# Decoder layer: quantised weight blocks placed differently over the projections, their scales kept on chip, and the output stage's queries stored from another queue

## The chip, the cores and the metric

The kernel runs on one core of a Trainium2 chip, as one launch. The metric is the device time of one execution in microseconds. Before the change the median of 3 runs is 2457.3 us (2450.29 to 2460.09).

## The reference

A pre-norm decoder layer on x of shape (16, 112, 1024), all in float32:

```python
x = x + attn(layernorm(x))                 # 32 heads, ALiBi, causal
x = x + xattn(layernorm(x), ctx, mask)     # ctx (16, 375, 1024), 8 groups of keys and values
x = x + ffn(layernorm(x))
# attn: qkv = clip(x @ w_qkv.T, -8, 8); q, k = layer_norm(q)*w+b, layer_norm(k)*w+b
# ffn:  down(silu(gate(x)) * up(x)), 2752 wide, each a linear layer with
#       fake_quant on both sides: s = max(|t|)/127 per row; round(t/s)*s
```

The weights of the feed-forward layer come as float32. They have to be divided by a scale for each row of outputs (its largest absolute value over 127), rounded to whole numbers, and turned so that the contracted dimension lies on the partitions.

## The kernel before

The 1792 tokens are 14 tiles of 128. Five stages follow each other, each a block of its own with a barrier at its end: the projections (`projections_block`), self-attention with the keys and values of the context, the output stage (`output_block`: self-attention's output projection, the sum, the norm, and the queries of cross-attention), cross-attention, and the feed-forward layer. Products of float32 precision are made of three passes, high x high, rest x high and high x rest, where high is the operand rounded to the format of TensorE's fast float32 pass and rest what is left.

The projections have 42 slots: slot g is tile g % 14 of projection g // 14 (q, k, v). In a slot TensorE does 48 matmuls of 128x512 (lines 138 to 140). In the q third it also turns the next tile of the normalised x (line 792); the turned tile is stored to DRAM (`x_T`, line 633) and read again in the k and v thirds (line 600). ScalarE makes the high part of x (lines 669 and 672), GpSimd the rest (line 713) and, for q and k, the gain and the shift. VectorE measures and normalises x and the results (lines 735 to 744), and clips (line 758). The k weights are split in slots 2 to 10, the v weights in slots 15 to 23. SP issues the loads and stores of each slot in the order of the code; after its wait for the split of tile g+1 come the load of tile g+3 and the load of the block of slot g+1 (line 334).

Beside that work the class `Integers` quantises 30 blocks of the feed-forward weights, one to a slot in the list `slots`: 22 "inner" blocks (gate and up rows together, 128 x 2048 float32, 1024 KB, turned in 16 pieces) and then 8 "outer" blocks (down matrix, 128 x 2816, 1408 KB, turned in 22 pieces). A block goes through: load; in its slot VectorE's maximum (line 346), scale (348) and reciprocal (350), ScalarE's store of the scale to DRAM (357) and its rounding (365); a slot later VectorE's conversion to bf16 (377); two slots later TensorE's turning (390), ScalarE's copy out of PSUM (403) and its store (410, 512 or 704 KB). The scale of a block is one number for each partition (two for an inner block), so its store writes 128 or 256 pieces of 4 bytes. On ScalarE the rounding of slot g comes ahead of the high part of x of slot g+2. The slots are 3, 5, 7, 9, 11, 13; then 14 to 27 without 18 and 23; then 28 to 39.

In the output stage a tile's order on TensorE is: the projection of the next tile (into one accumulator, freed when VectorE has added x), the turning of the last tile's queries, this tile's queries, the turning of the next normalised tile. All turnings need an identity matrix, which SP loads first in the stage (line 1259). The finished queries of a tile (`qT`, one buffer) are stored by GpSimd (line 1294), one or two DMAs a tile, 28 in all. The stage ends with a barrier of all engines. In its last iteration SP issues the first loads of the cross-attention stage.

## Time and profile before

| | |
|---|---|
| profiled execution | 2470.58 us, span 2468.8 us |
| TensorE busy | 2313.3 us (94% of the span) |
| VectorE / ScalarE / GpSimd busy | 1490.2 / 1172.6 / 905.4 us |
| mean granted TensorE clock | 0.974 of full speed |
| projections | until about 589 us; TensorE resumes at 591 |
| output stage | about 1090 to 1450 us |
| DMA traffic | 350.70 MB, mean 142 GB/s |
| stores from ScalarE's queue (q10) | 11600 packets, 17.86 MB |

The page gives the busy time of each engine; the view of windows gives it for a stretch, with the granted clock, the busy share of the 16 DMA engines and their rate; the timeline lists instructions in order of time with the idle time before them and what ended it. A row begins with its start and its duration in us.

### The profile page before, as it was taken

The numbers are of one execution on the slowest core, as the hardware profiler recorded it, in microseconds if no ns is written. First come the engines' busy times: TensorE is split into PE (matmuls) and PEld (weight loads), VectorE is DVE, ScalarE is ACT, GpSimd is POOL, SyncE is SP. The second block draws the span as 40 slices with busy tenths as digits, with TensorE's granted clock in tenths as the row PEclk, the third lists the DMA queues.
The fourth block names the chain that finished last, engine by engine and source line by source line (L and its number), as shares of the span: only waits on it lengthen the run. The fifth ranks groups of instructions, "written<-read, shape, count | busy, mean of one in ns | idle before, by whom it ended". The sixth has DMA issues, their size and how long they took to land. (4 is left out here: it accounts for less than half of the span.)

```text
span 2468.8 us, 43025 instructions
## 1 busy us (share of the span) xinstructions
PE 2313.3 (94%) x15596; PEld 1766.1 (72%) x15596; DVE 1490.2 (60%) x3724; ACT 1172.6 (47%) x3107; POOL 905.4 (37%) x918
## 2 busy tenths in 40 slices
PE   7999999777999999989999978999999978999998
PEld 6877777666888888867888857888788844444444
DVE  6976874344555566544332249888988835555554
ACT  3433433343555555552111159888988832222221
POOL 3556663111333333310101137656665612222221
PEclk9999999889999999999999979999999989999999
DMA  6878879996444444463434365445545372111110
GB/s 231 215 194 206 217 212 180 202 229 207 131 151 153 153 152 150 134 224 95 128 99 115 100 154 153 111 125 133 158 107 138 92 283 101 44 43 43 43 43 35
DMA packets 149810, 350.70 MB, mean 142 GB/s; under 512 B 35344, under 2 KB 83216, under 8 KB 146416
## 3 DMA queue, kind: packets, MB, share of 16 engines
q1 hardware_dynamic: 134032, 315.41, 44.0%
q10 hardware_dynamic: 11600, 17.86, 3.1%
q0 software_dynamic: 3968, 14.68, 2.7%
q8 instruction: 126, 2.06, 0.4%
q14 instruction: 84, 0.69, 0.1%
HBM read 235.04 MB, written 112.86 MB: 141 GB/s over the span
## 5 line engine op out<-in xcount | busy, mean ns | idle before, releaser
L1621 ACT ACTIVATE x_prob<-x_prob,x_least 112x375 f32<-112x375 f32 x512 | 309.4, 607 | 45.3 <-DVE x_least L1702 44.0
L138 PE MATMUL a_acc<-a_w_high,a_x_high 128*128 128x512 f32 x672 | 274.3, 408 | 30.4 <-POOL a_x_rest L713 24.0
L1702 DVE CUSTOM_DVE_ANT_0 x_prob<-x_score,x_hide 112x375 f32<-112x375 f32 x512 | 272.7, 543 | 41.9 <-issue 38.4
L1828 PEld LDWEIGHTS x_turned_p<-x_ident,x_prob 112*125 112x125 f32 x1536 | 244.3, 191 | 53.2 <-issue 9.1
L140 PE MATMUL a_acc<-a_w_high,a_x_rest 128*128 128x512 f32 x672 | 267.6, 398 | 0.0
L945 ACT ACTIVATE s_prob<-s_biased,s_least 112x112 f32<-112x112 f32 x512 | 193.2, 379 | 156.3 <-DVE s_least L1052 154.0
L139 PE MATMUL a_acc<-a_w_rest,a_x_high 128*128 128x512 f32 x672 | 267.3, 398 | 0.0
L1828 PE MATMUL x_turned_p<-x_ident,x_prob 112*125 112x112 f32 x1536 | 253.1, 274 | 13.3 <-ACT x_probT L1615 7.1
L1010 POOL TENSOR_TENSOR s_scaled<-s_prob,s_inverse 112x448 f32<-112x448 f32 x128 | 136.5, 1067 | 306.9 <-PE s_turned_p L1135 254.4
L2111 POOL TENSOR_TENSOR f_h<-f_gated,f_upped 128x512 f32<-128x512 f32 x84 | 99.0, 1179 | 364.3 <-ACT f_gated L2093 362.9
L1810 PE MATMUL x_score<-x_k,x_q 96*112 96x376 f32 x512 | 213.5, 421 | 14.0 <-PEq L2181 11.7
L1684 POOL TENSOR_SCALAR x_prob<-x_prob,x_inverse 112x375 f32<-112x375 f32 x384 | 224.4, 602 | 0.0
L1682 POOL TENSOR_TENSOR x_prob<-x_prob,x_inverse 112x375 f32<-112x375 f32 x128 | 110.7, 865 | 202.1 <-DVE x_inverse L1707 202.1
L138 PEld LDWEIGHTS a_acc<-a_w_high,a_x_high 128*128 128x128 f32 x672 | 130.0, 193 | 60.3 <-POOL a_x_rest L713 27.8
L365 ACT ACTIVATE i_raw<-i_raw,a_round_up,i_most 128x1024 f32<-128x1024 f32 (+1 forms) x52 | 74.2, 1468 | 176.6 <-DVE i_most L350 171.4
L2093 ACT ACTIVATE f_gated<-f_gated,f_x_scale 128x512 f32<-128x512 f32 x84 | 57.6, 686 | 205.8 <-DVE f_gated L2142 205.8
L713 POOL TENSOR_TENSOR a_x_rest<-a_xin,a_x_high 128x1024 fp32r<-128x1024 f32 x28 | 78.4, 2800 | 202.4 <-ACT a_x_high L672 202.4
L1294 POOL DMA_DIRECT2D cross_q<-c_qT_parts x28 | 31.8, 1173 | 326.7 <-DVE c_qT_parts L1366 326.7
L140 PEld LDWEIGHTS a_acc<-a_w_high,a_x_rest 128*128 128x128 f32 x672 | 129.5, 193 | 28.5
L139 PEld LDWEIGHTS a_acc<-a_w_rest,a_x_high 128*128 128x128 f32 x672 | 130.3, 194 | 25.8
L1047 DVE TENSOR_TENSOR s_biased<-s_score,s_bias 112x448 f32<-112x448 f32 x128 | 79.4, 621 | 106.1 <-PE s_score L1127 104.7
L2142 DVE TENSOR_TENSOR f_gated<-f_gate_acc,f_gate_scale 128x512 f32<-128x512 f32 x84 | 54.2, 645 | 146.8 <-PE f_up_acc L2051 146.8
(174 smaller groups left out, 5867.4 us busy)
## 6 DMA issues: line engine op xcount, KB each, us to landing
s_ctx<-in_ctxT SPq DMA_DIRECT2D x16, 1504.0 KB, 6.6
i_raw<-in_w_inner SPq DMA_DIRECT2D x22, 1024.0 KB, 11.6
x_q<-cross_q SPq DMA_DIRECT2D x96, 224.0 KB, 5.1
x_k<-cross_kT SPq DMA_DIRECT2D x96, 188.0 KB, 3.3
a_xin<-x_T SPq DMA_DIRECT2D x28, 512.0 KB, 7.9
cross_kT<-s_k2T SPq DMA_DIRECT2D x16, 752.0 KB
ffn_gate_up<-i_result ACTq DMA_DIRECT2D x22, 512.0 KB, 8.5
i_raw<-in_w_down SPq DMA_DIRECT2D x8, 1408.0 KB, 19.1
```

The source lines that it names most:

```text
L138: pe.matmul(out, a[0], b[0], start=first, stop=False)
L139: pe.matmul(out, a[0], b[1], start=False, stop=False)
L140: return pe.matmul(out, a[1], b[0], start=False, stop=last)
L945: act.activation(prob[u.i][:, j, :], biased[u.i][:, j, :], ACT.Exp, bias=least[u.i][:, j:j + 1], scale=-1.0, accum_out=total[u.i][:, j:j + ...
L1010: pool.tensor_tensor(scaled[u.i][:, :, :], prob[u.i][:, :, :], inverse[u.i][:, :].rearrange("p (q o) -> p q o", o=1).to_broadcast([S, QUAD ...
L1621: act.activation(tile, tile, ACT.Exp, bias=least[u % RING][:, j:j + 1], scale=-1.0, accum_out=total[u % RING][:, j:j + 1]).then_inc(exp_do ...
L1682: pool.tensor_tensor(tile[:, 0, :], tile[:, 0, :], factor[:, 0:1].to_broadcast([S, S2]), ALU.mult).then_inc(scale_done, 1)
L1684: pool.tensor_scalar(tile[:, j, :], tile[:, j, :], factor[:, j:j + 1], 1.0, ALU.mult, ALU.mult).then_inc(scale_done, 1)
L1702: dve.tensor_tensor_reduce(out=prob[u % RING][:, j, :], in0=score[h % SCORES][0:S, 0:S2], in1=hide[:, :], scale=-SCALE, scalar=-NEG, op0=A ...
L1810: pe.matmul(score[h % SCORES][0:S, 0:S2P], q_in[n % 2][:, j, h % HALF_HEADS // QUADS, :], k_in[n % 2][:, j, :], start=True, stop=True).the ...
L1828: ins = pe.transpose(turned_p[bank][0:SC, c, 0:S], prob[u % RING][:, j, c * SC:(c + 1) * SC], ident[0:S, 0:S])
L2111: pool.tensor_tensor(h[:, chunk(c)], gated[u.i][:, 0:sizes[c] * P], upped[u.i][:, 0:sizes[c] * P], ALU.mult).then_inc(h_done[u], 1)
```

## The change

The scales of all 30 blocks are written into one tile in SBUF of 52 columns. In the last slot TensorE turns that tile, ScalarE copies it and stores it to DRAM in one DMA; the 30 single stores go. The list of slots changes: 9 blocks in the q third, 13 in the k third, and the 8 outer ones in slots 28, 29, 31, 32, 34, 35, 37 and 38. In the output stage TensorE projects tiles 0 and 1 before it waits for the identity and turns tile 0, and SP stores the queries of tile t-2 in its iteration of tile t, with the last two after the loop; GpSimd has no work left there.

```diff
--- before.py
+++ after.py
@@ -268,7 +268,7 @@
 
     def __init__(self, sem):
         self.rows_stored = [sem(f"a_stored{i}") for i in range(2)]
-        self.scale_stored = [sem(f"i_scale_stored{i}") for i in range(2)]
+        self.scales_stored = sem("i_scales_stored")
         self.blocks_stored = sem("i_stored")
         self.att_stored = Signal(sem, "s_att_stored", dma=True)
         self.kv_stored = Signal(sem, "s_kv_stored", per=2, dma=True)
@@ -277,8 +277,8 @@
     def wait_projections(self, sp, blocks):
         for i in range(2):
             sp.wait_ge(self.rows_stored[i], 16 * (3 * TILES // 2))
-            sp.wait_ge(self.scale_stored[i], 16 * len(range(i, blocks, 2)))
         sp.wait_ge(self.blocks_stored, 16 * blocks)
+        sp.wait_ge(self.scales_stored, 16)
 
     def wait_self(self, sp):
         for i in range(2):
@@ -305,10 +305,12 @@
         self.raw = [mem(f"i_raw{i}", [P, most * P], F32) for i in range(2)]
         self.whole = mem("i_whole", [P, most, P], BF16)
         self.result = mem("i_result", [P, most, P], BF16)
-        self.most = [mem(f"i_most{i}", [P, 3, wide], F32) for i in range(2)]
+        self.most = [mem(f"i_most{i}", [P, 2, wide], F32) for i in range(2)]
+        self.scales = mem("i_scales", [P, 2 * ROWS + KC], F32)
+        self.scales_sb = mem("i_scales_turned", [2 * ROWS + KC, P], F32)
         self.turned = psum("i_turned", [P, 2 * KC, P], BF16)
         self.loaded = [sem(f"i_loaded{i}") for i in range(2)]
-        self.scale_stored = late.scale_stored
+        self.scales_turned, self.scales_copied, self.scales_stored = sem("i_scales_turned"), sem("i_scales_copied"), late.scales_stored
         self.most_done, self.scale_done, self.inverse_done = sem("i_most_done"), sem("i_scale_done"), sem("i_inverse_done")
         self.round_done, self.whole_done = sem("i_round_done"), sem("i_whole_done")
         self.turn_done, self.taken, self.stored = sem("i_turn_done"), sem("i_taken"), late.blocks_stored
@@ -332,6 +334,13 @@
 
                 sp.wait_ge(self.whole_done, u - 1)
             sp.dma_start(raw, kind["src"](row)).then_inc(self.loaded[u % 2], 16)
+
+    def scale(self, u):
+
+        kind, row, _ = self.of(u)
+        if kind["wide"] == 1:
+            return self.scales[:, 2 * ROWS + row:2 * ROWS + row + 1]
+        return self.scales[:, 0:2 * ROWS].rearrange("p (w r) -> p w r", w=2)[:, :, row:row + 1].rearrange("p w r -> p (w r)")
 
     def find_scale(self, dve, slot):
         u = self.item(slot, 0)
@@ -341,20 +350,22 @@
             dve.wait_ge(self.loaded[u % 2], 16 * (u // 2 + 1))
             if u >= 2:
 
-                dve.wait_ge(self.scale_stored[u % 2], 16 * (u // 2))
                 dve.wait_ge(self.round_done, u - 1)
             dve.tensor_reduce(most[:, 0, :], raw, AX.X, ALU.max, apply_absolute_value=True).then_inc(self.most_done, 1)
             dve.wait_ge(self.most_done, u + 1)
-            dve.tensor_scalar(most[:, 1, :], most[:, 0, :], 1.0 / QMAX, QMIN_SCALE, ALU.mult, ALU.max).then_inc(self.scale_done, 1)
+            dve.tensor_scalar(self.scale(u), most[:, 0, :], 1.0 / QMAX, QMIN_SCALE, ALU.mult, ALU.max).then_inc(self.scale_done, 1)
             dve.wait_ge(self.scale_done, u + 1)
-            dve.reciprocal(most[:, 2, :], most[:, 1, :]).then_inc(self.inverse_done, 1)
-
-    def store_scale(self, act, slot):
-        u = self.item(slot, 0)
-        if u is not None:
-            kind, row, _ = self.of(u)
-            act.wait_ge(self.scale_done, u + 1)
-            act.dma_start(kind["scales"](row), self.most[u % 2][:, 1, 0:kind["wide"]], allow_slow_non_contiguous=True).then_inc(self.scale_stored[u % 2], 16)
+            dve.reciprocal(most[:, 1, :], self.scale(u)).then_inc(self.inverse_done, 1)
+
+    def turn_scales(self, pe, turned, ident):
+        pe.wait_ge(self.scale_done, len(self.items))
+        pe.transpose(turned[0:2 * ROWS + KC, 0, :], self.scales[:, :], ident[:, :]).then_inc(self.scales_turned, 1)
+
+    def store_scales(self, act, turned, scale_rows):
+        act.wait_ge(self.scales_turned, 1)
+        act.activation(self.scales_sb[:, :], turned[0:2 * ROWS + KC, 0, :], ACT.Copy).then_inc(self.scales_copied, 1)
+        act.wait_ge(self.scales_copied, 1)
+        act.dma_start(scale_rows, self.scales_sb[:, :]).then_inc(self.scales_stored, 16)
 
     def round(self, act, slot):
         u = self.item(slot, 0)
@@ -362,7 +373,7 @@
             kind, _, raw = self.of(u)
             act.wait_ge(self.inverse_done, u + 1)
             for w in range(kind["wide"]):
-                ins = act.activation(raw[:, w, :], raw[:, w, :], ACT.Identity, bias=self.round_up[:, 0:1], scale=self.most[u % 2][:, 2, w:w + 1])
+                ins = act.activation(raw[:, w, :], raw[:, w, :], ACT.Identity, bias=self.round_up[:, 0:1], scale=self.most[u % 2][:, 1, w:w + 1])
             ins.then_inc(self.round_done, 1)
 
     def make_whole(self, dve, slot):
@@ -532,7 +543,7 @@
         self.load_v(sp, 0)
 
 
-def projections_block(nc, sem, x, weights, gains, shifts, xT, outs, kinds, items, consts, late, following):
+def projections_block(nc, sem, x, weights, gains, shifts, xT, outs, kinds, items, scale_rows, consts, late, following):
 
 
 
@@ -700,8 +711,9 @@
                 chunk = w_chunk(g - 1)
                 if chunk is not None:
                     splits[chunk[0]].round(act, chunk[1], chunk[1] + 1)
-                integers.store_scale(act, g)
                 integers.round(act, g)
+                if g == SLOTS - 1:
+                    integers.store_scales(act, turned, scale_rows)
 
         @block.gpsimd
         def _(pool):
@@ -813,6 +825,8 @@
                         transpose(g + 1)
                     if k in (2, 4):
                         integers.turn(pe, g, k // 2 - 1)
+                    if g == SLOTS - 1 and k == 1:
+                        integers.turn_scales(pe, turned, ident)
                 ins.then_inc(multiplied, 1)
 
 
@@ -1264,6 +1278,12 @@
             def load_x(at):
                 ahead.load_x(sp, at)
 
+            def store_queries(at):
+                sp.wait_ge(result_done[at], result_done.count(at))
+                for b, token, start, size in batches_of(at.t):
+                    sp.dma_start(q_out[b, :, :, token:token + size],
+                                 as32(qT[:, :, :, start:start + size].rearrange("p a m n -> p (a m) n"))).then_inc(out_stored[at], 16)
+
             load_x(At(0, 1))
             split.load(sp, KC)
             late.wait_self(sp)
@@ -1277,23 +1297,18 @@
                 sp.dma_start(x_out[ds(at.t * P, P), :], xsum[at.i][:, :]).then_inc(sum_stored[at], 16)
                 if has_behind(at, 2):
                     load_x(at + 2)
+                if at.t >= 2:
+                    store_queries(at - 2)
                 if last:
 
                     sp.wait_ge(out_stored[at - 3], out_stored.count(at - 3))
                     following.load_first(sp)
 
             straight(sp, TILES, body)
+            store_queries(At(TILES // 2 - 1, 0))
+            store_queries(At(TILES // 2 - 1, 1))
             for i in range(2):
                 sp.wait_ge(sum_stored[At(TILES // 2 - 1, i)], sum_stored.count(At(TILES // 2 - 1, i)))
-
-        @block.gpsimd
-        def _(pool):
-            def body(at, last):
-                pool.wait_ge(result_done[at], result_done.count(at))
-                for b, token, start, size in batches_of(at.t):
-                    pool.dma_start(q_out[b, :, :, token:token + size],
-                                   as32(qT[:, :, :, start:start + size].rearrange("p a m n -> p (a m) n"))).then_inc(out_stored[at], 16)
-            straight(pool, TILES, lambda at, first, last: body(at, last))
 
         @block.scalar
         def _(act):
@@ -1384,8 +1399,6 @@
 
         @block.tensor
         def _(pe):
-            pe.wait_ge(fixed_in, 16)
-
             def multiply(out, lhs, w, split_before=None):
                 for k in range(KC):
                     if split_before is not None:
@@ -1418,10 +1431,12 @@
                 ins.then_inc(turn_done[at], 1)
 
             project(At(0, 0), 0)
+            project(At(0, 1))
+            pe.wait_ge(fixed_in, 16)
             turn(At(0, 0))
 
             def body(at, first, last):
-                if not last:
+                if not first and not last:
                     project(at + 1)
                 if not first:
                     turn_q(at - 1)
@@ -2200,13 +2215,11 @@
 
     scale_rows = scratch("ffn_scale_rows", [2 * ROWS + KC, P])
 
-    inner = dict(src=lambda r: w_inner[:, ds(r, 1), :, :].rearrange("w r p n -> p (w r) n"), dst=lambda r: gate_up[ds(r, 1), :, :].rearrange("r p n -> p (r n)"),
-                 scales=lambda r: scale_rows[0:2 * ROWS, :].rearrange("(w r) p -> p w r", w=2)[:, :, ds(r, 1)].rearrange("p w r -> p (w r)"), wide=2, blocks=KC)
-    outer = dict(src=lambda r: w_down[ds(r, 1), :, :].rearrange("r p n -> p r n"), dst=lambda r: down_rows[ds(r, 1), :, :].rearrange("r p n -> p (r n)"),
-                 scales=lambda r: scale_rows[ds(2 * ROWS + r, 1), :].rearrange("r p -> p r"), wide=1, blocks=ROWS)
+    inner = dict(src=lambda r: w_inner[:, ds(r, 1), :, :].rearrange("w r p n -> p (w r) n"), dst=lambda r: gate_up[ds(r, 1), :, :].rearrange("r p n -> p (r n)"), wide=2, blocks=KC)
+    outer = dict(src=lambda r: w_down[ds(r, 1), :, :].rearrange("r p n -> p r n"), dst=lambda r: down_rows[ds(r, 1), :, :].rearrange("r p n -> p (r n)"), wide=1, blocks=ROWS)
 
     kinds = {"inner": inner, "outer": outer}
-    slots = [3, 5, 7, 9, 11, 13] + [TILES + t for t in range(TILES) if t not in (4, 9)] + [2 * TILES + t for t in range(TILES - 2)]
+    slots = [t for t in range(2, TILES) if t % 3 != 1] + [TILES - 1] + [TILES + t for t in range(TILES) if t != 6] + [2 * TILES + t for t in range(TILES - 2) if t % 3 != 2]
     rows = [("inner", r) for r in range(ROWS)] + [("outer", r) for r in range(KC)]
     items = [(slot, *row) for slot, row in zip(slots, rows)]
     with phase_semaphores(nc) as shared:
@@ -2216,7 +2229,7 @@
         weights = FeedForwardWeights(nc, shared, gate_up, scale_rows)
         cross_ahead = CrossAhead(nc, shared, weights, cross_q, k2T, v2, mask, consts)
         with phase_semaphores(nc) as sem:
-            projections_block(nc, sem, x, (wqT, wkT, wvT), (q_gain, k_gain), (q_shift, k_shift), xT, qkv, kinds, items, consts, late, self_ahead)
+            projections_block(nc, sem, x, (wqT, wkT, wvT), (q_gain, k_gain), (q_shift, k_shift), xT, qkv, kinds, items, scale_rows, consts, late, self_ahead)
         with phase_semaphores(nc) as sem:
             self_attention_block(nc, sem, *qkv, ctxT, attT, k2T, v2, len(items), late, self_ahead, output_ahead)
         with phase_semaphores(nc) as sem:
```

## Rows read from the trace of the kernel before

**Rows 1.** Windows by third; stretch, length, busy us (instructions) per engine, clock, DMA share, GB/s

```profile
17.00:196.00 179.00, 173.61 (x855) 143.42 (x856) 140.51 (x202) 69.72 (x81) 99.38 (x40) 0.99 0.71 200
196.00:371.00 175.00, 167.89 (x851) 136.79 (x850) 126.55 (x152) 71.57 (x69) 111.77 (x42) 0.98 0.83 215
371.00:588.00 217.00, 181.50 (x946) 145.91 (x944) 80.09 (x73) 78.34 (x54) 41.79 (x17) 0.93 0.93 211
```

**Rows 2.** Timeline of TensorE in the first third

```profile
99.61 0.39 PE L139 MATMUL a_acc<-a_w_rest,a_x_high 128*128 128x512 f32 x1
99.84 0.39 PE L140 MATMUL a_acc<-a_w_high,a_x_rest 128*128 128x512 f32 x1
...
109.76 1.07 PE L390 MATMUL i_turned<-a_ident,i_whole 128*128 128x128 bf16 x16
```

**Rows 3.** The page's DMA issues; count, size, median us to landing

```profile
i_raw<-in_w_inner SPq DMA_DIRECT2D x22, 1024.0 KB, 11.6
...
i_raw<-in_w_down SPq DMA_DIRECT2D x8, 1408.0 KB, 19.1
```

**Rows 4.** Timelines of SP, VectorE, ScalarE and GpSimd around the first large block

```profile
421.55 0.50 SPq L334 DMA_DIRECT2D i_raw<-in_w_down  x1
...
444.89 3.09 DVE L346 TENSOR_REDUCE i_most<-i_raw 128x1 f32<-128x2816 f32 x1 [10.51 <-DMA i_raw<-in_w_down]
...
448.58 2.73 ACT L365 ACTIVATE i_raw<-i_raw,a_round_up,i_most 128x2816 f32<-128x2816 f32 x1 [13.88 <-DVE i_most L350]
...
452.34 2.83 POOL L713 TENSOR_TENSOR a_x_rest<-a_xin,a_x_high 128x1024 fp32r<-128x1024 f32 x1 [19.67 <-ACT a_x_high L672]
```

**Rows 5.** The scales' tensor, then the page's queues (packets, MB, share of 16 engines)

```profile
L357 ACTq DMA_DIRECT2D ffn_scale_rows<-i_most x30: 326/370/3227, 66.2 to 555.5; - x30
...
q1 hardware_dynamic: 134032, 315.41, 44.0%
q10 hardware_dynamic: 11600, 17.86, 3.1%
```

**Rows 6.** VectorE in the first third, and its line 348 (ns min/median/max)

```profile
55.50 1.22 DVE L758 TENSOR_SCALAR a_result<-a_acc 128x1024 f32<-128x1024 f32 x1 [3.01 <-PE a_acc L140]
...
69.08 1.21 DVE L758 TENSOR_SCALAR a_result<-a_acc 128x1024 f32<-128x1024 f32 x1
...
L348 DVE TENSOR_SCALAR i_most<-i_most x30: 153/169/2222, 63.9 to 555.4; 128x2 f32<-128x2 f32 x22, 128x1 f32<-128x1 f32 x8
```

**Rows 7.** Timeline of ScalarE, a wait for the store of turned x

```profile
153.55 1.02 ACT L680 ACTIVATE a_xT<-a_turned 128x1024 f32<-128x1024 f32 x1 [5.84 <-DMA x_T<-a_xT]
```

**Rows 8.** Timelines of TensorE and VectorE at the start of the output stage

```profile
1096.02 0.80 PE L138 MATMUL c_acc<-c_wo_high,c_att_high 128*128 128x512 f32 x1 [8.40 <-DMA c_ident<-in_ident]
1113.98 1.09 PE L1417 MATMUL c_turned<-c_ident,c_xn 128*128 128x128 f32 x8 [4.26 <-DVE c_xn L257]
...
1092.56 8.03 DVE L214 TENSOR_TENSOR c_wo_rest<-c_wo_raw,c_wo_high 128x1024 fp32r<-128x1024 f32 x7
...
1113.87 9.17 DVE L214 TENSOR_TENSOR c_w_rest<-c_w_raw,c_w_high 128x1024 fp32r<-128x1024 f32 x8
...
1127.65 1.23 DVE L1354 TENSOR_TENSOR c_sum<-c_acc,c_x 128x1024 f32<-128x1024 f32 x1 [2.35 <-PE c_acc L140]
```

**Rows 9.** Timelines at the ends of the output stage and of self-attention

```profile
1439.41 1.23 DVE L1366 TENSOR_TENSOR c_qT_parts<-c_turned_q,c_qT_parts 128x1024 fp32r<-128x1024 f32 x1 [10.94 <-ACT c_qT_parts L1322]
...
1440.94 2.25 POOL L1294 DMA_DIRECT2D cross_q<-c_qT_parts  x2 [9.93 <-DVE c_qT_parts L1366]
...
1449.99 1.25 PE L1810 MATMUL x_score<-x_k,x_q 96*112 96x376 f32 x3 [11.67 <-PEq L2181]
...
1088.33 0.56 SPq L895 DMA_DIRECT2D self_attT<-s_att  x1
...
1090.24 0.06 DVE L1344 MEMSET c_eps<- 128x1 f32 x1 [1.93 <-PEq L2181]
```

## Prediction

> **What bounds the kernel now.** I read the busy table and the 40 slices first: TensorE is busy 94% of the span, so only its idle time, its slow clock and its own work can be won. I then cut the stage of the projections, which the change touches most, into its three projections (q, k, v) with the view of windows [rows 1]. TensorE is idle 179 - 173.6 = 5.4 us in the first, 175 - 167.9 = 7.1 us in the second and 217 - 181.5 = 35.5 us in the third, where the granted clock is 0.93 and the DMA engines are busy 93% of the time.
>
> What a third should take comes from the timeline. Matmuls follow each other at 99.84 - 99.61 = 0.23 us (0.227 over a longer run), 48 to a slot: 10.9 us. Turning one block of 16 pieces costs TensorE about 1.0 us, one of 22 pieces 22/16 of it, 1.4 us [rows 2]; the first third also turns x, about 0.9 us in each of 13 slots (its slots without a block start 11.8 us apart). A slot is one tile of one projection, and 14 make a third. So the thirds need: q 14 x 10.9 + 12 + 5 blocks x 1.0 = 170; k 152.6 + 11 = 164; v 152.6 + 6 x 1.0 + 8 x 1.4 = 170. The excess is 9 + 11 + 47 = 67 us, and 47 of it is in v, where the eight large blocks of the down matrix sit in eight slots running.
>
> Why v stalls, the timeline shows as a ring. The load of a large block is issued at 421.55 and VectorE's maximum over it starts only at 444.89, having waited for the DMA; ScalarE's rounding waits for that until 448.58, the split of x queued behind it on ScalarE feeds GpSimd at 452.34, and that ends at 455.17, when TensorE resumes after 9.7 us idle [rows 4]. From the maximum to the split's end is 455.17 - 444.89 = 10.3 us, and SP issues the next loads behind that split. So a load's landing plus 10.3 us has to fit between the split that releases it and the split two tiles on: two slots, 24.6 us, when every slot has a block. A large load's median landing is 19.1 us, a small one's 11.6 [rows 3]: 29.4 us doesn't fit, 21.9 does.
>
> **The change part by part.**
>
> *Blocks spread by bytes.* Work stays, places change. Blocks turned in the thirds go from 5, 11, 6+8 large to 7, 13, 2+8 large; TensorE's own work moves by +2, +2 and -4 us. The large blocks now come two in three slots, so every third slot breaks the ring.
> Bytes decide how far the v third can shrink. It now moves 217 us x 211 GB/s = 45.8 MB at 0.93 share, 227 GB/s per unit of share. It loses three small loads (3.1 MB), one large (1.4 MB) and four small stores (2.1 MB): 6.7 MB, 29 us of DMA time. Its busy DMA time becomes 0.93 x 217 - 29 = 173 us, less some 4 us for the scales (below): 169 us. At the same share of 0.93 that is 181 us; TensorE alone needs 152.6 + 2 + 11.4 = 166. I take 181: -36 us. Ends: 169 (all stalls but a few gone, -48) and 217 (nothing).
> The q third gets three more loads and two more stores, 4.2 MB: 15 us of DMA time at 200/0.71 = 282 GB/s, share (127 + 15)/186 = 0.76, below what k bears now. VectorE is nearer its limit: an iteration that finds a scale ran 69.08 - 55.50 = 13.6 us [rows 6] with nothing idle at its end, and the new pairs of neighbouring slots add a 1.22 us conversion to it: about 14.8, then about 10 for the one after, 13.6 before: 38.4 us per three slots, against TensorE's 3 x 11.8 + 2 = 37.4. That is 1 us a triple for three triples; I take 4 us with later tiles of x. With the turns, q +6 (ends +2 and +20). The k third gets one large load and two stores more, 9 us of DMA time at a share that stays near 0.85: +3 (ends +2 and +8).
> Sum of the stage: -36 + 6 + 3 = -27 us.
>
> *Scales kept and stored in one piece.* Gone are 30 small stores from ScalarE's queue [rows 5], 22 of 256 and 8 of 128 four-byte pieces: 6656 of that queue's 11,600 packets. The queue's 17.86 MB at the rate of SP's queue (44.0% for 315.41 MB) would be 2.5% of the engines' time, it takes 3.1%; the rest, 0.6% of 2469, is 15 us, 0.5 us a store (ends 0 and 2.5). Beside TensorE it is worth only what the v third saves (4 us, in the sum). Each issue, 0.37 us on ScalarE, was in the ring too: below 0.4 us a block. VectorE's wait for an older scale goes; none of its idle time in the trace ends on such a store. Added are one transposition, one copy and one store of 26 KB, in the last slot, ahead of its last ten matmul pairs: 0.2 us on TensorE.
>
> *Output stage, its start.* TensorE waits 8.40 us for the identity and begins at 1096.02. Without that wait it needs the first rest of the weights: VectorE starts these at 1092.56, seven in 8.03 us, so the first is there by 1093.7: -2.3 us. Then today TensorE is idle 4.26 us for the normalised tile, turns it at 1113.98 and projects tile 1 [rows 8]. New order: projection 0 takes 1109.7 - 1096.0 = 13.7 us and ends at 1107.4; projection 1 waits 1.2 us for the sum to free the accumulator, and takes 10.9 to 1119.6; the turn takes 1.0. Next are the queries of tile 0, which want the split tile. VectorE does it behind eight rests of 9.17 us: normalised at 1111.6, rests to 1120.8, the tile's other rest and the split (1.2 each) to 1123.2. Today the queries start when projection 1 ends, at 1127.6. Gain 4.4 us (ends 2.3 and 6.5). What is late next is that split.
>
> *Output stage, its end.* GpSimd issues the last queries from 1440.94, 2.25 us, and TensorE's first matmul of the next stage is at 1449.99, 6.8 us after GpSimd ended. At the end of self-attention, where SP stores last (1088.33 for 0.56 us), the next stage begins at 1090.24, 1.35 us after [rows 9]. I read the difference as the barrier waiting for GpSimd's DMAs. From SP's queue: queries split at 1440.64, two issues of 0.45 us, 1.35 us: 1442.9. Gain 7 us (ends 0 and 7.5).
> SP gets 28 issues, each behind a wait for the split queries of two tiles before. Behind it on SP stand the next tile's loads, which wait some 20 us for a projection anyway. The exception is the last iteration: the cross stage's first loads come out about 4.5 us later, still 25 us before that stage starts; hidden. If that cover went, it would cost at most those 4.5 us.
> The Trainium skill says the opposite of my 7 us: in "DMA: Bandwidth & Descriptors", section "Issuing engines are not separate DMA queues", issuing from several engines only saves the issuing sequencer's time. By that rule rival D holds. The two ends of stages in rows 9 speak against it but don't decide it, since GpSimd issues nothing at any other stage's end.
>
> *Sum.* -27 - 4.4 - 7 = -38 us on the profiled execution of 2470.6 us: 2432. That one is 13.3 us above the median of the three runs, 2457.3. Carried over: **2420 us**.
>
> **The rivals.**
> A. *The DMA engines bound the whole stage.* The thirds move 200, 215 and 211 GB/s: nearly one rate. If that is all they give for this mix, spreading wins nothing and only the 11 us of the output stage stay: 2446. For it: the equal rates. Against: share 0.71 in the first third, so it isn't full.
> B. *The v third falls to TensorE's own work*: 166 + 3 = 169 us instead of 181, -12 more: 2408. For it: 19.1 us to landing is a figure of the crowded third. Against: a share of 1.0 would be wanted.
> C. *The first two thirds choke, and the kernel is slower.* ScalarE's copy of turned x waits for the store of the tile before; at 153.55 it waited 5.8 us [rows 7], and TensorE idled 4 us right behind it. The loads are denser there now. If that wait and VectorE's lateness cost 5 us in the slots 3 to 27, half of them, 12 x 5 = 60 us are added: 2480. It decides from about 3 us a slot, which eats the 38. VectorE has its own path to it: the tiny scale operation took 153 ns at its shortest and 2222 ns at its longest [rows 6], so it gets held up.
> The Trainium skill gives that a cause: "SBUF — State Buffer", section "SBUF: two separate sides", has VectorE and GpSimd share one port pair as an exclusive lock. The spread of the same instruction agrees; by the rule each of the three added blocks in q costs up to 2 us more, 6 in all, within the upper end given for q.
> D. *The stage end gains only its issue time.* If the 6.8 us behind GpSimd are the barrier's own and stay, only the shorter issue is won, 1443.2 - 1441.5 = 1.7 us, 5 less than forecast: 2425. For it: no row shows the barrier waiting for a DMA. Against: 6.8 us beside 1.35.
>
> **How the numbers follow.** Chances: forecast 0.56, A 0.17, B 0.10, C 0.06, D 0.11. Bounds of the unknown costs: stage of the projections from -43 to 0 without C; output stage from -4 to -14. Leaving the farthest fifth out gives 2402 to 2449. A measurement of this kernel tells about 0.5%, 12 us, from no change: faster means below 2445. Faster: forecast, B and D and near half of A, less what falls short in the forecast's tail: 0.83. Same: most of the rest of A, 0.12. Slower: C but for its mild half, and what else: 0.05.
>
> **What would show it.** Right: windows of the changed trace give about 185, 178 and 181 us for the thirds, TensorE idle under 15 us in the last; no wait of TensorE for the identity; first matmul of the output stage 2 us earlier relative to the first rest; the gap between the last turned queries and the first score 4 to 5 us instead of 11.7. Wrong: a v third above 200 us with its share at 0.93 or more (A); waits of ScalarE for the x store above 40 us in sum, or VectorE without idle time in the first third (C); the gap at the end still 9 us or more (D).

## The result

The changed kernel takes **2399.7 us** (median of 4 runs, 2398.22 to 2401.10) against 2456.7 us (2450.29 to 2460.09) for the kernel before, run beside it: a ratio of 0.9771, 95% interval [0.9752, 0.9791]. The forecast was 2420 us in a range of 2402 to 2449. The direction was right; the time lies 20 us under the forecast and 2.3 us under the range. Its profiled execution took 2400.39 us, with a span of 2398.6.

The two kernels differ in more than their medians. The one before scatters: in the five later sessions (chips 4, 14 and 15) its medians were 2445.3, 2441.7, 2443.0, 2444.0 and 2440.6 us, single runs between 2433 and 2459. The changed one gave 2398.8 us beside the first of these and 2398.5 us beside the third. So the change is worth 44 to 57 us, depending on the session, and the profile of before (2470.6 us) shows one of its long executions. Differences read off that profile are therefore too large (70.2 us against 57.0, 46.5 and 44.4), and what the edits are worth is taken from medians below.

The windows of the changed kernel, the columns as in [rows 1] (the last one ends at 520 us, 2 us before the stage's last matmul does):

```profile
17.00:196.00 179.00, 178.47 (x925) 148.00 (x926) 151.27 (x222) 82.18 (x93) 102.96 (x41) 1.00 0.66 231
196.00:371.00 175.00, 175.00 (x924) 144.22 (x923) 139.61 (x163) 86.41 (x78) 123.28 (x46) 1.00 0.68 248
...
371.00:520.00 149.00, 149.00 (x797) 121.85 (x796) 50.69 (x41) 54.04 (x36) 32.42 (x12) 1.00 0.66 227
```

TensorE is busy to within 0.6 us in all three, and its granted clock in the v third, 0.93 before, is 1.00: of the 47 us of excess there, 35.5 were idle time and the rest, 181.5 - 170 = 11.5 us by the prediction's sum of the work, was work done more slowly. Each third measured from its first matmul to that of the next, the last one to the end of its last matmul, they took 179.1, 174.8 and 216.8 us before, and take 172.9, 165.4 and 166.1 us now: 66 us less, of the 70.2 us that lie between the two profiled executions. And look at the last two columns. Before, 200, 215 and 211 GB/s kept the DMA engines busy 0.71, 0.83 and 0.93 of the time: 282, 259 and 227 GB/s per unit of share. Now it is 350, 365 and 344. The same bytes (35.8 + 37.6 + 45.8 = 119 MB before, 41.3 + 43.4 + 33.8 = 118.5 MB after) took 127 + 145 + 202 = 474 us of DMA time (share times length) and now take 118 + 119 + 98 = 335.

The landings say it too. These are the page's DMA issues after, for the two rows of [rows 3], whose medians were 11.6 and 19.1 us; the longest of the 30 landings is 10.2 us now and was 26.4:

```profile
i_raw<-in_w_inner SPq DMA_DIRECT2D x22, 1024.0 KB, 8.0
...
i_raw<-in_w_down SPq DMA_DIRECT2D x8, 1408.0 KB, 7.9
```

and the ring of [rows 4] has come apart: in the timelines of SP, GpSimd and VectorE after, a large block is loaded at 431.56, and VectorE begins its maximum at 442.61 without having waited for it; the split on GpSimd begins before that.

```profile
431.56 0.43 SPq L336 DMA_DIRECT2D i_raw<-in_w_down  x1
...
441.29 3.67 POOL L725 TENSOR_TENSOR a_x_rest<-a_xin,a_x_high 128x1024 fp32r<-128x1024 f32 x1 [10.11 <-ACT a_x_high L683]
...
442.61 3.08 DVE L354 TENSOR_REDUCE i_most<-i_raw 128x1 f32<-128x2816 f32 x1
```

The output stage gained little. Its first matmul is no longer held by the identity, the identity's wait being replaced by one for the first rest of the weights; TensorE then waits for the sum and, before the queries of tile 0, for the split tile, in the places that the prediction named:

```profile
1028.04 0.76 PE L138 MATMUL c_acc<-c_wo_high,c_att_high 128*128 128x512 f32 x1 [6.31 <-DVE c_wo_rest L214]
1043.52 0.47 PE L138 MATMUL c_acc<-c_wo_high,c_att_high 128*128 128x512 f32 x1 [1.41 <-DVE c_sum L1369]
1054.50 1.04 PE L1430 MATMUL c_turned<-c_ident,c_xn 128*128 128x128 f32 x8
1057.91 0.64 PE L138 MATMUL c_acc<-c_w_high,c_x_parts 128*128 128x512 f32 x1 [2.37 <-DVE c_x_parts L1377]
```

Its end, to be held against [rows 9] (SP, ScalarE, VectorE, TensorE):

```profile
1359.43 9.84 SPq L1284 DMA_DIRECT2D cross_q<-c_qT_parts  x2
...
1374.34 1.02 ACT L1337 ACTIVATE c_qT_parts<-c_turned_q 128x1024 fp32r<-128x1024 f32 x1 [5.01 <-DMA cross_q<-c_qT_parts]
...
1375.40 1.23 DVE L1381 TENSOR_TENSOR c_qT_parts<-c_turned_q,c_qT_parts 128x1024 fp32r<-128x1024 f32 x1 [17.07 <-ACT c_qT_parts L1337]
...
1376.65 1.56 SPq L1284 DMA_DIRECT2D cross_q<-c_qT_parts  x2
...
1379.84 1.25 PE L1825 MATMUL x_score<-x_k,x_q 96*112 96x376 f32 x3 [9.36 <-PEq L2196]
```

From the last split's end to the next stage's first score it is now 1379.84 - 1376.63 = 3.2 us, where it was 1449.99 - 1440.64 = 9.35. But SP's two issues for the last but one tile's queries took 9.84 us in all, their landing kept the only buffer of turned queries, and ScalarE waited 5.01 us for it. The whole stage, first matmul to first score, went from 353.97 to 351.80 us.

### The profile page after: what moved, and what is told of

Same layout as the page of the kernel before. It is cut to its first block and busy times, and to the rows that moved or that the text cites. A ratio compares the mean times of both kernels' runs of the same rounds, so it can differ in the third digit from the quotient of the medians.

```text
span 2398.6 us, 42998 instructions
## 1 busy us (share of the span) xinstructions
PE 2296.1 (96%) x15597; PEld 1757.3 (73%) x15597; DVE 1484.0 (62%) x3724; ACT 1175.4 (49%) x3108; POOL 877.5 (37%) x890
## 3 DMA queue, kind: packets, MB, share of 16 engines
q1 hardware_dynamic: 191824, 330.09, 43.5%
## 5 line engine op out<-in xcount | busy, mean ns | idle before, releaser
L1636 ACT ACTIVATE x_prob<-x_prob,x_least 112x375 f32<-112x375 f32 x512 | 309.3, 607 | 45.8 <-DVE x_least L1717 44.5
L138 PE MATMUL a_acc<-a_w_high,a_x_high 128*128 128x512 f32 x672 | 267.2, 398 | 6.4 <-DVE a_w_rest L214 6.4
L140 PE MATMUL a_acc<-a_w_high,a_x_rest 128*128 128x512 f32 x672 | 262.7, 391 | 0.0
L139 PE MATMUL a_acc<-a_w_rest,a_x_high 128*128 128x512 f32 x672 | 262.2, 390 | 0.0
L1825 PE MATMUL x_score<-x_k,x_q 96*112 96x376 f32 x512 | 213.9, 422 | 11.6 <-PEq L2196 9.4
L1625 DVE COPY x_probT<-x_turned_p 125x336 f32<-125x336 f32 x256 | 128.8, 503 | 22.0 <-PE x_turned_p L1843 20.3
L2090 PE MATMUL f_acc<-f_down,f_hT 128*128 128x512 bf16 x616 | 135.2, 379 | 1.2 <-ACT f_hT L2112 1.2
```

The costliest lines, as they stand in the source:

```text
L138: pe.matmul(out, a[0], b[0], start=first, stop=False)
L139: pe.matmul(out, a[0], b[1], start=False, stop=False)
L140: return pe.matmul(out, a[1], b[0], start=False, stop=last)
L1636: act.activation(tile, tile, ACT.Exp, bias=least[u % RING][:, j:j + 1], scale=-1.0, accum_out=total[u % RING][:, j:j + 1]).then_inc(exp_do ...
L1825: pe.matmul(score[h % SCORES][0:S, 0:S2P], q_in[n % 2][:, j, h % HALF_HEADS // QUADS, :], k_in[n % 2][:, j, :], start=True, stop=True).the ...
L2090: ins = pe.matmul(acc[:, n, :], hT[:, k, :], downT[:, 4 * n:4 * n + 4, k, :], start=k == 0, stop=k == ROWS - 1)
```

## The experiments

**First set: the change in its parts.** Theory S: the small stores of the scales slow all other DMA traffic. Its rivals: the gain is the new order of the blocks, or the removal of ScalarE's issues and VectorE's wait.

The change of the scales alone, on the kernel before:

```
-                integers.store_scale(act, g)
+                if g == SLOTS - 1:
+                    integers.store_scales(act, turned, scale_rows)
```

> The kernel before with one part of the change alone: the scales stay in SBUF and go out in one store; slots and output stage as before. Theory S (the 30 stores of 4-byte pieces slow all traffic of the projections, by far more than their own packets' time): the stage loses most of its excess of 67 us, 40 to 52 us faster in all, DMA share in the v third falls from 0.93 to near 0.7. Theory P (the placing of the large blocks in neighbouring slots makes the stalls): at most 8 us faster, the v third still about 210 us with a share near 0.9.

Measured: 2406.10 us, ratio 0.9843 [0.9806, 0.9880], 39 us under the kernel before in that session (2445.3 us). That is at the edge of theory S's range; the share in the v third falls to 0.79, not to 0.7.

The new order alone:

```
-    slots = [3, 5, 7, 9, 11, 13] + [TILES + t for t in range(TILES) if t not in (4, 9)] + ...
+    slots = [t for t in range(2, TILES) if t % 3 != 1] + [TILES - 1] + ...
```

> The kernel before with the new list of slots alone; each block's scale is still stored by itself in 4-byte pieces. Theory S: 0 to 15 us faster, stalls of TensorE spread over the thirds, MB per unit of DMA share stays near 230 to 280 GB/s. Theory P: 40 to 50 us faster, nearly no stalls.

Measured: 2433.21 us, 0.9942 [0.9920, 0.9964], 12 us under.

The kernel before with each scale stored a second time, into a tensor that nothing reads:

```
+            act.dma_start(kind["twin"](row), self.most[u % 2][:, 1, 0:kind["wide"]], ...).then_inc(self.scale_stored[u % 2], 16)
```

> The kernel before with each scale stored twice, the second time into a tensor that nothing reads: 60 stores of 4-byte pieces instead of 30. Theory S: the excess of 67 us over TensorE's own work about doubles, 30 to 80 us slower. By my prediction's price of 0.5 us a store at most 15 us slower; theory P: within 10 us of before.

Measured: 2464.06 us, 1.0081 [1.0049, 1.0112]: 19 us more. The sign is as theory S has it, the size is not.

> The changed kernel itself, on the same chip as the parts: 57 us faster than before, as measured. It is the measure for what the parts add up to.

Measured, the changed kernel again: 2398.79 us, 0.9815 [0.9784, 0.9845], 46.5 us under the kernel before and not 57, since that one is faster here.

Windows of the scales alone, then of the order alone:

```profile
17.00:196.00 179.00, 178.94 (x887) 148.68 (x888) 141.00 (x210) 71.26 (x83) 102.89 (x41) 1.00 0.58 208
196.00:371.00 175.00, 175.00 (x924) 144.25 (x923) 137.04 (x160) 81.65 (x76) 123.38 (x46) 1.00 0.65 237
371.00:520.00 149.00, 147.03 (x814) 119.69 (x813) 64.93 (x56) 68.13 (x45) 26.34 (x11) 1.00 0.79 261
```

```profile
17.00:196.00 179.00, 177.72 (x906) 147.14 (x906) 150.96 (x219) 81.02 (x92) 101.29 (x40) 1.00 0.81 231
196.00:371.00 175.00, 159.91 (x816) 128.99 (x815) 129.90 (x144) 74.51 (x70) 108.38 (x39) 0.97 0.89 208
371.00:520.00 149.00, 145.87 (x781) 119.25 (x780) 61.77 (x60) 60.72 (x41) 44.99 (x17) 1.00 0.75 217
```

With the scales alone all eight large blocks still sit in eight slots running, at a v third of 172 us, and TensorE idles 2 us. With the order alone, the stall only moves: the v third falls to 169.3 us, and the k third, which now holds 13 blocks, rises to 187.4 with TensorE idle 15 us. So the scales carry most, and the order of the blocks hardly matters once their stores are gone: of the 7.3 us between the kernel with the scales alone and the changed one, the output stage accounts for 3.0 + 0.6 (fourth set), and the thirds take 172.9 + 165.4 + 166.1 = 504.4 us instead of 172.1 + 163.4 + 172.3 = 507.8. In the v third of the scales alone, the large loads land after 8.0 us at the median, where they took 19.1: with short landings, eight neighbours no longer stall.

**Second set: what of the stores costs.** All four kernels keep the scales in SBUF (the 2406.10 us kernel) and add 30 stores from ScalarE's queue at the places of the old ones, with nothing that reads them.

```
+            act.wait_ge(self.scale_done, u + 1)
+            act.dma_start(kind["extra"](row), self.scale(u), ...).then_inc(self.extra_stored[u % 2], 16)
...
+    extra_rows = scratch("extra_rows", [2 * ROWS + KC, P])       # dense: pieces of 4 bytes touch
+    extra_rows = scratch("extra_rows", [2 * ROWS + KC, P, P])    # pitch: ... [..., 0:1], 512 bytes apart
```

The dense one:

> e1 (scales kept, one store at the end) with the 30 stores of 4-byte pieces put back beside it, into a tensor that nothing reads, in the old layout: the pieces of a block lie next to each other in DRAM, 512 bytes a row. Theory S: the slowness comes back whole, within 10 us of before (some 39 us above e1), DMA share back to 0.9 in the v third. If instead VectorE's wait or the order of the code made e1 fast, it stays within 10 us of e1.

Measured: 2439.76 us, 0.9985 [0.9959, 1.0011]. All of the gain is gone.

The same pieces, 512 bytes apart:

> As e4_dense, but each 4-byte piece goes to a line of its own, 512 bytes from the next: same count, same size, no two pieces in one 512-byte row. If the pieces slow each other by hitting the same row, this is near e1 (39 us faster than before). If the number of small pieces or their size is what costs, it is like e4_dense, within 10 us of before.

Measured: 2406.96 us, 0.9850 [0.9794, 0.9905].

Pieces of 512 bytes, from a tile of ones:

> As e5_pitch, but each piece is 512 bytes long: the same number of pieces, 128 or 256 a store, and 128 times the bytes (3.4 MB in all, 1% of the traffic). If size below 512 bytes is what costs (a read and a write for each piece), it is near e1, at most 8 us above it. If the number of pieces costs, it is within 10 us of e4_dense. The stored data are a constant; nothing reads them.

Measured: 2406.73 us, 0.9847 [0.9801, 0.9894].

512 bytes or 1 KB out of one partition:

> As e4_dense, but the extra store of a block is 512 or 1024 bytes out of one partition, so there are 30 more issues and waits of ScalarE and hardly any pieces. Theory S in each form: like e1, within 4 us. If the issue on ScalarE (0.37 us and its wait, ahead of the rounding) is the cost, it is like e4_dense. The stored data are a constant; nothing reads them.

Measured: 2408.56 us, 0.9853 [0.9807, 0.9900]. That is 2.5 us over the kernel without these stores, in another session: the issues and ScalarE's waits for them are not the cost.

Dense and 512 bytes apart have the same number of stores, pieces and bytes, the same issues and waits. The page's line of ScalarE's queue shows nearly the same (packets, MB, share of 16 engines), the dense one first:

```profile
q10 hardware_dynamic: 11665, 17.88, 2.5%
```

```profile
q10 hardware_dynamic: 11665, 17.88, 2.3%
```

and the windows from 196 us on don't, dense first again:

```profile
196.00:371.00 175.00, 170.42 (x880) 139.09 (x879) 134.68 (x154) 75.79 (x72) 120.19 (x45) 0.99 0.86 221
371.00:520.00 149.00, 136.22 (x732) 110.16 (x731) 63.22 (x56) 63.90 (x43) 27.99 (x12) 0.97 0.90 225
```

```profile
196.00:371.00 175.00, 175.00 (x924) 144.21 (x924) 137.17 (x160) 82.21 (x76) 122.50 (x46) 1.00 0.66 238
371.00:520.00 149.00, 148.46 (x828) 121.16 (x827) 64.09 (x56) 68.71 (x45) 26.40 (x11) 1.00 0.80 263
```

So it is neither the number of small pieces nor their size, nor ScalarE's issue, nor VectorE's wait: it is where the pieces fall in DRAM.

**Third set: how near is near.** The 512 of the pitched kernel goes to 32, 64, 128, then 8 and 16 bytes. The theories say what two pieces must share to do harm: R a row of 512 bytes, L a line of 64, N the same 32; by T they must touch.

```
-    extra_rows = scratch("extra_rows", [2 * ROWS + KC, P, P])
+    extra_rows = scratch("extra_rows", [2 * ROWS + KC, P, 8])    # and 16, 32, 2, 4
```

> As the kernel with only the scales changed, plus 30 extra stores of 4-byte pieces from ScalarE's queue, here 32 bytes apart in DRAM. Theory L (two pieces must share a 64-byte line to hold each other up): half of the harm of adjacent pieces or more, 2415 to 2440 us, v third 180 to 200 us. Theory T (pieces must touch): 2407, as at 512 bytes. Theory R (pieces must share a 512-byte row): 2440, as when adjacent.

Measured: 2406.23 us, 0.9847 [0.9820, 0.9875].

> The same with the pieces 64 bytes apart. Theory L: 2407 us, thirds of 171, 163 and 171 us. Theory T: 2407 too. Theory R: 8 pieces to a row, still well above 2407, 2420 to 2440, with a v third of 185 us or more.

Measured: 2407.13 us, 0.9849 [0.9822, 0.9877].

> The same with the pieces 128 bytes apart. Theories L and T: 2407 us. Theory R: 4 pieces to a row, 2412 to 2430 us.

Measured: 2407.97 us, 0.9852 [0.9824, 0.9880]. Theories L and R have fallen: two pieces in one 64-byte line or one 512-byte row do each other no harm that can be told.

> The same with the pieces 8 bytes apart, four to each 32 bytes. Theory N: 2425 to 2440 us, v third of 185 us or more, more than 150 packets over 2 us. Theory T: 2407 us and no such packets.

Measured: 2418.80 us, 0.9905 [0.9870, 0.9939].

> As the kernel with only the scales changed, plus 30 extra stores of 4-byte pieces, here 16 bytes apart in DRAM, so two to each 32 bytes. Theory N (pieces must lie in the same 32 bytes to hold each other up): 2412 to 2430 us, with packets of over 2 us in the DMA engines' records, of which the kernel with adjacent pieces has 334 and the one at 512 bytes 1. Theory T (the pieces must touch): 2407 us and no such packets.

Measured: 2409.49 us, 0.9868 [0.9827, 0.9910]. Theory T has fallen too, by the 8 bytes. Of theory N the order is right and the numbers are not: both times lie below its ranges (2425 to 2440 and 2412 to 2430 us), and there were 34 packets of over 2 us at 8 bytes, where it had more than 150, and none at 16. By time alone, the 2409.49 us at 16 bytes are only 1.5 us above the kernel with 128 bytes; harm at 16 bytes is seen better in the count of packets below.

The trace's DMA records, one for each packet, show what is held up. Counted in each profiled execution over the 600 us from its first packet; times in us are the sum over the packets divided by the 16 engines, and 509 of the 4-byte packets belong to no store of scales:

```
                           4 B packets, q10   packets over 1 us   over 2 us   us of
                           count   us         count   us          count       the run
kernel before              7632    5.7        1050    141.9       443         2470.6
order of blocks alone      7632    5.0         909    110.8       334         2435.0
scales stored twice       14768   14.8        1245    148.5       374         2462.1
extra stores, touching     7645    4.6         939    110.1       334         2441.8
  8 bytes apart            7645    4.4         391     34.8        34         2419.0
  16 bytes apart           7645    4.3         193     14.7         0         2409.3
  32 bytes apart           7645    4.3         111      8.3         0         2404.9
  512 bytes apart          7645    4.3         114      8.7         0         2406.2
scales alone                509    0.3         121      9.2         0         2406.2
changed kernel              509    0.3          94      7.0         0         2400.4
```

The small pieces themselves are quick: 9 ns at the median, in every kernel. What grows is other transfers' packets: those of 4 KB have a median of 159 ns everywhere, but with touching pieces some 300 to 400 of them take 2 to 8.9 us. With the touching extra stores, half of the packets of over 2 us begin 4.6 to 7.2 us behind the first piece of a burst, whose pieces begin over some 3 us. The count of packets over 1 us falls as 8, 4, 2 and 1 pieces share 32 bytes: 939, 391, 193, 111. Without sharing, it is 98 to 131 in the kernels with pieces 64 and 128 bytes apart, 512 bytes long or in one row, so the 193 at 16 bytes stand clear of that, by one profile. Why storing twice costs only 19 us isn't shown: its 148.5 us of long packets can't be held against the 141.9 of the kernel before, whose profile is of a long execution. The Trainium skill, page "DMA: Bandwidth & Descriptors", section "How a descriptor splits into AXI transactions", gives 32 bytes as the width of one beat; between 16 bytes apart and 32 the extra long packets end here, which fits that width. That pieces which share a beat's width have to be written one after the other is a guess, and no run here looks inside it.

How it looks in the DMA view, 222 to 234 us in 40 parts (busy tenths, then GB/s), first with the order of blocks alone, then the changed kernel:

```profile
DMA  9999999967097997999969999959614403489989
GB/s 410 437 396 424 396 383 315 232 68 55 14 232 260 232 150 137 123 123 109 123 82 82 123 164 191 109 41 109 82 55 41 27 0 109 205 328 341 382 287 382
```

```profile
DMA  8538899999999999999999999999610000000000
GB/s 82 123 137 273 287 246 287 341 355 396 437 410 423 437 437 423 451 369 410 410 410 382 410 423 423 410 437 437 273 55 27 27 27 0 0 0 0 0 0 0
```

A 9 in the first line can stand over 410 GB/s or over 82. Busy share is time in which packets are open, not bytes moved.

**Fourth set: the output stage.** The changed kernel again, as the base of the next three:

> The changed kernel again, on the chip of e7, e8 and e9: 2398 to 2401 us, against which these are read.

Measured: 2398.51 us, 0.9812 [0.9793, 0.9831].

With the queries stored from GpSimd, as before:

```
-                if at.t >= 2:
-                    store_queries(at - 2)
...
+        @block.gpsimd
+        def _(pool): ...
```

> The changed kernel with one part undone: the queries of the output stage are stored from GpSimd's queue again. From the trace of the changed kernel: the stage's end loses the 6.1 us between the last split and the next stage's first score (9.35 against 3.2), and wins back the 3.9 us by which ScalarE's last copy was late (it waited 5.0 us for the store of tile 12, whose issue on SP took 9.8 us behind the cross stage's loads). Net 2 us slower than the changed kernel. My prediction's 7 us would make it 7 us slower; rival D 1.7 us.

Measured: 2399.13 us, 0.9814 [0.9795, 0.9833]. Moving the queries gained 0.6 us, which is nothing that can be told. Its traces of GpSimd and TensorE show both halves of [rows 9] again, the 6.8 us behind GpSimd's issue (1378.92 - 1372.14) among them:

```profile
1369.89 2.25 POOL L1308 DMA_DIRECT2D cross_q<-c_qT_parts  x2 [10.54 <-DVE c_qT_parts L1380]
...
1378.92 0.94 PE L1824 MATMUL x_score<-x_k,x_q 96*112 96x376 f32 x2 [11.66 <-PEq L2195]
```

The DMA records say what fills them: the last packet of GpSimd's stores ends at 1377.1 us, 1.8 us before the first score, and in the kernel before at 1448.1, 1.9 us before it. In the changed kernel the next stage doesn't wait for SP's: 1621 of the last tile's 4096 packets end after the first score.

With TensorE's old order at the start (the wait for the identity first, the turn behind projection 0):

```
+            pe.wait_ge(fixed_in, 16)
...
             project(At(0, 0), 0)
-            project(At(0, 1))
-            pe.wait_ge(fixed_in, 16)
             turn(At(0, 0))
```

> The changed kernel with TensorE's old order at the start of the output stage (wait for the identity, projection 0, turn, projection 1). The two traces differ by 2.0 us before the first matmul and 1.6 us up to the first queries: 3.6 us slower than the changed kernel; my prediction said 4.4.

Measured: 2401.46 us, 0.9823 [0.9805, 0.9841], 3.0 us over the changed kernel, 2.7 of them in the first matmul's wait (8.97 us for the identity, 6.31 without).

The last two tiles' queries stored from ScalarE's queue, and the first turn placed inside projection 1:

```
-            project(At(0, 1))
-            pe.wait_ge(fixed_in, 16)
-            turn(At(0, 0))
+            project(At(0, 1), between=turn_first)    # at k == 5
```

> The changed kernel with two mends in the output stage: the queries of the last two tiles are stored from ScalarE's queue instead of SP's, and the first turn sits inside projection 1 (after 5 of its 8 blocks of weights), so that the split of tile 0 is made beside its rest. Expected: ScalarE's wait of 5.0 us for the store goes (3.9 us on the path), SP's 1.6 us of issue at the end become 0.8, and TensorE's wait of 2.4 us for the split goes: 5 to 7 us faster than the changed kernel. If the late store was not on the path, only about 2 us.

Measured: 2396.96 us, 0.9805 [0.9787, 0.9823]: 1.5 us under the changed kernel, not 5 to 7. The start gives that: the queries of tile 0 begin 28.5 us behind the first matmul instead of 29.9, though TensorE's wait for the split tile is still 2.19 us. The end gives nothing, since the long issue has only moved to ScalarE:

```profile
1355.00 6.99 ACTq L1339 DMA_DIRECT2D cross_q<-c_qT_parts  x2
...
1370.42 1.02 ACT L1335 ACTIVATE c_qT_parts<-c_turned_q 128x1024 fp32r<-128x1024 f32 x1 [4.45 <-DMA cross_q<-c_qT_parts]
```

Last, the first turn as there, and from SP's queue tile 12's queries ahead of the cross stage's loads:

```
                     sp.wait_ge(out_stored[at - 3], out_stored.count(at - 3))
+                    store_queries(at - 1)
                     following.load_first(sp)
```

> The changed kernel with its first turn inside projection 1 (as in the run with both mends) and tile 12's queries stored from SP's queue ahead of the cross stage's first loads, tile 13's behind them. If the 5.0 us that ScalarE waited at the end for tile 12's store came from that store's place behind the loads, the wait goes, the first score comes some 3.5 us earlier and the time is 2393 to 2395 us, 3 under the kernel with both mended. If the store's landing is slow for its own small pieces, nothing moves: 2397. If the cross stage's loads come late instead, 2399 or more, with TensorE waiting for x_k or x_q at that stage's start.

Measured: 2399.43 us, 0.9818 [0.9791, 0.9845]. No gain. ScalarE's wait is gone as expected, but now it is tile 13's issues, right behind the loads, that take 7.68 us, and TensorE's next stage begins 1.6 us after them:

```profile
1369.87 7.68 SPq L1284 DMA_DIRECT2D cross_q<-c_qT_parts  x2
...
1379.17 1.25 PE L1830 MATMUL x_score<-x_k,x_q 96*112 96x376 f32 x3 [11.65 <-PEq L2201]
```

None of the three ways of storing ends the stage earlier. In all three, the issues that come within some 3 us of the cross stage's first loads take 7 to 10 us, where two take some 1.5 to 3 us in the rest of the stage. It isn't only a matter of what stands ahead in the same queue: on ScalarE's queue they took 6.99 us, and the loads were in SP's. What holds them stays open; no run varied the loads. No kernel run here beats the changed one by more than 2 us.

## Why the prediction was right and wrong

**The bound and the ring: borne out.** TensorE's own times were given as 170 + 2, 164 + 2 and 170 - 4 us; the thirds now measure 172.9, 165.4 and 166.1. The ring asked for landing + 10.3 us within 24.6 us: with 7.9 us to landing it is 18.2, and the stalls are gone, even where eight large blocks follow each other (the scales alone).

**The price of the small stores: wrong, and this is the step that failed.** The prediction took the queue's own packet time above a clean rate, 15 us for 30 stores, and held the share per byte of all else to be given, so that only 4 us of TensorE's time were put to it. Their own packets take even less, 5.7 us. But the DMA time of the same bytes fell by 474 - 335 = 139 us, 4.6 us a store, where the upper end was 2.5. Part of that belongs to the long execution; yet the long packets alone differ by 110.1 - 8.7 = 101 us between touching pieces and pieces 512 bytes apart, 3.4 us a store. By medians the scales alone give 39 us, where 37 were forecast for everything. The sign of it stood in the prediction: 282, 259 and 227 GB/s per unit of share in thirds with 6, 11 and 13 stores of scales. They were used as a constant of each third, and it wasn't asked why they fell. The Trainium skill's rule that pieces under 512 bytes cost a read-modify-write (page "DMA: Bandwidth & Descriptors", section "Specifications") would have warned of small stores, but the runs don't bear it out: pieces of 4 bytes, 32 to 512 bytes apart, gave 2406.2 to 2408.0 us and pieces of 512 bytes 2406.7. It makes no difference between pieces 4 and 32 bytes apart, and the runs do, by 33 us.

**The v third, -36: too small.** It was put at 181 us by DMA time at a share of 0.93, and fell to TensorE's own 166. That is rival B's end, though not by its way: B wanted a share near 1, and it is 0.66. Its 2408 us were still too high, with the q and k thirds growing in them. **The q and k thirds, +6 and +3: wrong sign**, -6.2 and -9.4 in the profiles. VectorE's 38.4 us in three slots never became the bound: it is busy 151.27 of 179 us in q, with the added conversions in, and TensorE is never held. In the run of the order alone, with the scattered stores still there, the k third did grow, by 12.6 us: the sum's sign for k was right for a kernel that keeps them. The order of blocks was then worth 12 us in all, where -27 stood for the stage with the stores priced at 4.

**Output stage, start, -4.4: 3.0 measured.** The wait for the identity gave 2.7 (8.97 to 6.31 us), where 2.3 was said. The split tile is what is late next, as said, and TensorE waits 2.37 us for it.

**Output stage, end, -7: the wait went as said, the gain is nil.** With GpSimd storing last, the next stage starts 6.8 us behind the last issue in two kernels, 1.8 and 1.9 us behind the last packet; with SP storing last, 1.6 us behind the issue, while packets still land. That fits a wait for GpSimd's stores to land; no run varied how long they take. Rival D took the 6.8 us for the barrier's own, and is refuted in that, though its gain of 1.7 us is nearer to what was measured than 7. SP's last two issues took 1.56 us instead of 0.9. And of SP's queue it was said that the other order would be hidden or cost at most 4.5 us; the cost came from the other side. Issued right behind the cross stage's first loads, the queries took 9.84 us to issue, and one buffer of turned queries put that on ScalarE, VectorE and the last store. The step put an issue at 0.45 us wherever it stands: it named what is queued behind the moved issues, not what is being moved when they are made. The Trainium skill's page "DMA: Bandwidth & Descriptors", section "Issuing engines are not separate DMA queues", had it that only the issuing sequencer's time is saved by a change of queue, and the time agrees (0.6 us), though its reason isn't what the rows show: two effects of several us cancel.

**The rivals.** A (the DMA engines bound the stage) falls with shares of 0.66 to 0.68. C (the first two thirds choke) falls: no wait of ScalarE for the x store is left, where four took 14.7 us. VectorE's scale operation is still held up, 152 ns at its shortest and 2243 ns at its longest, with three more blocks in q, and TensorE never waits for it.

**The range.** Its low end came from bounds that priced a store by itself. A cost laid on other transfers was in neither end.

## What to carry to other kernels

Where a transfer scatters 4-byte pieces that land next to each other in DRAM, don't price it by its own packets; compare GB/s per unit of DMA share between stretches with and without it, and look at how long the other transfers' longest packets are. Turn such data on chip and store it as rows, or, if it must be scattered, put the pieces 32 bytes apart, which cost nothing measurable here. When an issue is moved to another queue, list what is being moved when it will be made, as well as what comes behind it, and which buffer its landing frees.

## What the hardware showed that was not expected

Thirty stores of at most 1 KB each cost 39 us of a 2445 us kernel, by holding packets of other transfers, most of them of 4 KB and 159 ns at the median, for up to 8.9 us. The harm went from +33.7 us (touching) over +12.7 (8 bytes apart) and +3.4 (16) to +0.1 (32), each against the 2406.1 us of the kernel with the scales alone, measured in other sessions; those with 8 and 16 bytes ran on another chip. Kernels with touching pieces also scatter more from run to run: the order alone 2424 to 2439 us and the touching extra stores 2431 to 2448, against spreads under 5 us with them 8 bytes apart or more; the stores done twice (2462 to 2467) don't show it. And the same 14.7 MB of queries make 3968 packets from GpSimd's queue and about 58,000 from SP's (191,824 packets of that queue against 134,032), with no difference in time that could be told.
